# Loads issued from ScalarE's queue in a graph kernel, with six edge buffers, later node slots and a ring of five

## The diff under test

The edge loads and the zero stores of the attention, and the streamed operands of the layers, are issued by ScalarE; SyncE keeps the other stores and the loads of blocks. The attention has six edge buffers in place of four, and loads five chunks ahead. The node slots come one chunk later in both parts, while the loads of their sums stay where they were. The layers use five ring buffers in place of four.

```diff
+EDGES = 6
-WORK_COLS = 7000
+WORK_COLS = 9600
@@ node_slots
-        c = SUPER * g + STARTS[q] if n + 2 < BLOCKS else None
+        c = SUPER * g + STARTS[q] + 1 if n + 2 < BLOCKS else None
@@ layers, gpsimd (tensor likewise: u % RING)
-                    if u >= SLOTS:
-                        pool.wait_ge(s["summed"].sem, s["summed"].done(u - SLOTS))
-                    gather_chunk(pool, m, s, c, u % SLOTS, D, m.tables[w.l])
+                    if u >= RING:
+                        pool.wait_ge(s["summed"].sem, s["summed"].done(u - RING))
+                    gather_chunk(pool, m, s, c, u % RING, D, m.tables[w.l])
@@ layers, sync
             for w in sweeps:
-                table_done(sp, w.l)
-                sent = 0
-                while sent < STREAM:
-                    stream(w, sent)
-                    sent += 1
...
-                    while sent < min(STEPS, steps_done(c - SKIP) + STREAM):
-                        stream(w, sent)
-                        sent += 1
@@ layers, scalar
             for w in sweeps:
-                turns = 0
+                turns = sent = 0
+                table_done(act, w.l)
+                while sent < STREAM:
+                    stream(w, sent)
+                    sent += 1
...
                     keep(w, c)
                     if i is not None:
                         second(w, i)
+                    while sent < min(STEPS, steps_done(c - SKIP - 1) + STREAM):
+                        stream(w, sent)
+                        sent += 1
@@ attention
-        starts[n] = SUPER * g + STARTS[q] + 1 if n < BLOCKS - 2 else None
+        starts[n] = SUPER * g + STARTS[q] + 2 if n < BLOCKS - 2 else None
@@ attention, sync
-            for c in range(SLOTS):
-                load(c)
...
-                if c + SLOTS < CHUNKS:
-                    load(c + SLOTS)
                 after_store(c - 1)
-                if ZERO_FROM <= c < ZERO_FROM + BLOCKS:
-                    if c == ZERO_FROM:
-                        sp.wait_ge(s["zeros"].sem, 1)
-                    sp.dma_start(block_rows(m.adj, c - ZERO_FROM), m.zero_rows).then_inc(s["zeroed"], 16)
@@ attention, scalar
+            def load(c):
+                k = c % EDGES
+                if c >= EDGES:
+                    act.wait_ge(s["oht"].sem, s["oht"].done(c - EDGES))
+                    act.wait_ge(s["right"].sem, s["right"].done(c - EDGES))
+                    act.wait_ge(s["masked"].sem, s["masked"].done(c - EDGES))
+                    act.wait_ge(s["bwd"].sem, s["bwd"].done(c - EDGES))
+                first = window(act, m, c)
...
+            for c in range(EDGES - 1):
+                load(c)
             for c in range(CHUNKS + 1):
                 if c < CHUNKS:
                     own_side(c)
                     soften(c)
+                if c + EDGES - 1 < CHUNKS:
+                    load(c + EDGES - 1)
+                if ZERO_FROM <= c < ZERO_FROM + BLOCKS:
+                    if c == ZERO_FROM:
+                        act.wait_ge(s["zeros"].sem, 1)
+                    act.dma_start(block_rows(m.adj, c - ZERO_FROM), m.zero_rows).then_inc(s["zeroed"], 16)
                 if c - 1 in slot_at:
                     turned(slot_at[c - 1])
```

More of the change, by code:

```diff
@@ L977, in layers @@
 def layers(nc, m, a):
-    stack, block, s = phase(nc, "layers", rows0=None, rows1=None, rows2=None, rows3=None,
+    stack, block, s = phase(nc, "layers", rows0=None, rows1=None, rows2=None, rows3=None, rows4=None,
                             consts=0, onehot=0, summed=2, kept=2, store0=None, store1=None,
@@ L1052, in _ @@
             for w in sweeps:
-                table_done(sp, w.l)
-                sent = 0
-                while sent < STREAM:
-                    stream(w, sent)
-                    sent += 1
                 def chunk(c):
-                    nonlocal sent
                     i = w.slot_at(c)
@@ L1134, in chunk @@
                     u = w.chunk0 + c - SKIP
-                    k, parity, i = u % SLOTS, u % 2, w.slot_at(c)
+                    k, parity, i = u % RING, u % 2, w.slot_at(c)
                     def tiles(which, only=False):
@@ L1141, in tiles @@
                         return last
-                    pe.wait_ge(s[f"rows{k}"], 16 * TILES * (u // SLOTS + 1))
+                    pe.wait_ge(s[f"rows{k}"], 16 * TILES * (u // RING + 1))
                     pe.wait_ge(s["onehot"].sem, s["onehot"].done(u))
@@ L1230, in _, with stream @@
         def _(act):
+            def stream(w, d):
+                u = w.step0 + d
+                k, j, half = u % STREAM, d % BLOCKS, d // BLOCKS
+                act.wait_ge(s["streamed"].sem, s["streamed"].free(u))
+                act.dma_start(m.a_rows[:, k, :], m.adj[j * P:(j + 1) * P, half * HALF:(half + 1) * HALF]).then_inc(s[f"stream{k}"], 16)
+                act.dma_start(m.m_rows[:, k, :], block_rows(m.tables[w.l], j)).then_inc(s[f"stream{k}"], 16)
             def keep(w, c):
@@ L1280, in _ @@
             for w in sweeps:
-                turns = 0
+                turns = sent = 0
[3 more added lines that the diff above has]
+                    sent += 1
                 def chunk(c):
-                    nonlocal turns
+                    nonlocal turns, sent
                     i = w.slot_at(c)
@@ L1304, in attention @@
     stack, block, s = phase(nc, "attend", rows0=None, rows1=None, rows2=None, rows3=None, rows4=None,
-                            edges0=None, edges1=None, edges2=None, edges3=None, consts=0,
+                            edges0=None, edges1=None, edges2=None, edges3=None, edges4=None, edges5=None, consts=0,
                             oht=0, right=1, kinds=1, masked=0, red=0, leaky=0, xt=1, fwd=0, bwd=0, mt=1, diff=1,
@@ L1317, in attention @@
         g, q = divmod(n + 2, GROUP)
-        starts[n] = SUPER * g + STARTS[q] + 1 if n < BLOCKS - 2 else None
+        starts[n] = SUPER * g + STARTS[q] + 2 if n < BLOCKS - 2 else None
     slot_at = {c: n for n, c in starts.items() if c is not None}
-    assert len(slot_at) == BLOCKS - 2 and max(slot_at) < CHUNKS - 1
+    assert len(slot_at) == BLOCKS - 2 and max(slot_at) < CHUNKS
     def stored(eng, chunks):
@@ L1327, in edges_in @@
     def edges_in(eng, c):
-        eng.wait_ge(s[f"edges{c % SLOTS}"], 16 * loads * (c // SLOTS + 1))
+        eng.wait_ge(s[f"edges{c % EDGES}"], 16 * loads * (c // EDGES + 1))
     def rows_in(eng, c):
@@ L1358, in _ @@
         def _(sp):
[L1359 to L1374, removed]
             def window_out(c):
@@ L1415, in _ @@
                     message_out(slot_at[c - 2])
-                if c + SLOTS < CHUNKS:
-                    load(c + SLOTS)
                 after_store(c - 1)
-                if ZERO_FROM <= c < ZERO_FROM + BLOCKS:
-                    if c == ZERO_FROM:
-                        sp.wait_ge(s["zeros"].sem, 1)
-                    sp.dma_start(block_rows(m.adj, c - ZERO_FROM), m.zero_rows).then_inc(s["zeroed"], 16)
             window_out(CHUNKS - 1)
-            if CHUNKS - 2 in slot_at:
-                message_out(slot_at[CHUNKS - 2])
+            for c in (CHUNKS - 2, CHUNKS - 1):
+                if c in slot_at:
+                    message_out(slot_at[c])
             x1_out(BLOCKS - 2)
@@ L1437, in kinds_of @@
             def kinds_of(c):
-                k = c % SLOTS
+                k = c % EDGES
                 edges_in(pe, c)
@@ L1542, in other_side @@
                     dve.wait_ge(s["right"].sem, s["right"].done(c - 1))
-                nc.vector.tensor_tensor(m.one_hotT, m.dst_bc[:, c % SLOTS, :], m.window_ps[:, c:c + 1].to_broadcast([P, CHUNK]),
+                nc.vector.tensor_tensor(m.one_hotT, m.dst_bc[:, c % EDGES, :], m.window_ps[:, c:c + 1].to_broadcast([P, CHUNK]),
                                         ALU.is_equal).then_inc(s["oht"].sem, 1)
             def score_of(c):
-                k = c % SLOTS
+                k = c % EDGES
                 at, cols = score_at(c), TILES * HEADS
@@ L1569, in run_maxima @@
             def run_maxima(c):
-                k, cols = c % SLOTS, TILES * HEADS
+                k, cols = c % EDGES, TILES * HEADS
                 edges_in(dve, c)
@@ L1675, in _ @@
         def _(act):
+            def load(c):
+                k = c % EDGES
+                if c >= EDGES:
[4 more added lines that the diff above has]
+                first = window(act, m, c)
+                sem = s[f"edges{k}"]
+                act.dma_start(m.dst_bc[:, k, :], a["dst_edges"][c:c + 1].to_broadcast([P, CHUNK])).then_inc(sem, 16)
+                act.dma_start(m.right[:, k, :], m.right_dram[bass.ds(first, P)]).then_inc(sem, 16)
+                act.dma_start(m.e_featT[:, k, :], featT[c:c + 1].rearrange("o f e -> (o f) e")).then_inc(sem, 16)
+                act.dma_start(m.e_mask[:, k, :], mask[c:c + 1].rearrange("o p n -> (o p) n")).then_inc(sem, 16)
+                act.dma_start(m.flags[:, k, :], bass.AP(tensor=m.flag_dram.tensor, offset=m.flag_dram.offset + c * CHUNK,
```

(11 more changed lines are left out.)

## The program it belongs to

```python
def attention(h):                                   # h = relu(layernorm(x))
    f = (h @ W_n).reshape(N, 8, 32)
    el, er = einsum('nhd,hdt->nht', f, attn_l), einsum('nhd,hdt->nht', f, attn_r)
    em = einsum('ef,hft->eht', edge_attr_16, attn_m)
    e = einsum('eht,et->eh', el[src] + er[dst] + em, edge_attr_4) / 3
    e = where(e > 0, e, 0.2 * e)
    a = exp(e - segment_max(e, dst)[dst])
    return segment_sum(f[src] * (a / segment_sum(a, dst)[dst])[:, :, None], dst)
def sage(x, pW, pb, lW, lb, rW):
    mean = segment_sum(relu(x @ pW + pb)[src], dst) / max(degree, 1)
    out = mean @ lW + lb + x @ rW
    return out / max(norm(out), 1e-12)
x = x + attention(relu(layernorm(x)))
h = relu(layernorm(x))
h = silu(sage(h, *w0)); h = silu(sage(h, *w1)); h = sage(h, *w2)
return x + layernorm(h) * ln_w + ln_b
```

## Where the time went without the edit

| | before |
|---|---|
| median of three runs | 4175.96 us (4174.72 to 4181.31) |
| the profiled execution's own time | 4176.37 us |
| its span in the profile | 4174.2 us |
| busy: PE / DVE / ACT / POOL | 78% / 44% / 22% / 67% |
| gathers of the layers (line 465) | 1995, 947 ns each |
| gathers of the attention (line 465) | 784, 963 ns each |
| DMA, mean | 176 GB/s |

### Its profile

How to read it: one execution, slowest core, us unless ns; L and a number is a source line. 1 busy time by engine, 2 the same in 40 slices (tenths; PEclk the granted TensorE clock), 3 DMA queues, 4 the chain that set the end, 5 groups by cost and what they waited for, 6 DMA issues and landing times.

```text
span 4174.2 us, 44678 instructions
## 1 busy us (share of the span) xinstructions
PE 3236.4 (78%) x12346; PEld 2343.0 (56%) x12346; DVE 1824.4 (44%) x5284; ACT 928.0 (22%) x2552; POOL 2797.6 (67%) x2940
## 2 busy tenths in 40 slices
PE   3478888877778776888888768888997677878765
PEld 2356666655556664555565545565665455555554
DVE  3466666665656662223333312233333233354353
ACT  2223333333333330111111101111112111111111
POOL 0355565577777635777777757777777577777775
PEclk9778888888888888999999889999999899989987
DMA  4457777655556645666665456666654466666653
GB/s 128 132 173 221 216 228 231 195 160 157 166 152 167 175 130 165 187 191 191 188 196 158 139 155 187 186 192 184 192 176 138 144 191 198 193 200 199 189 149 109
DMA packets 446748, 733.15 MB, mean 176 GB/s; under 512 B 113464, under 2 KB 296773, under 8 KB 446500
## 3 DMA queue, kind: packets, MB, share of 16 engines
q0 software_dynamic: 139888, 388.79, 34.0%
q1 hardware_dynamic: 304704, 339.31, 25.5%
q10 hardware_dynamic: 1908, 2.19, 0.2%
HBM read 610.83 MB, written 119.15 MB: 175 GB/s over the span
## 4 chain that ended last, share of the span: by engine, by line
POOL 37%; issue 12%; PE 8%; DMA 3%; DVE 0%; ACT 0%; SPq 0%; POOLq 0%; DVEq 0%
POOL ring L465 37%; PE ps L1139 4%; DMA ring<-message_table,src_index 2%; PE ps L1087 2%; DMA block_sums<-message_sums 1%; PE ps L1123 1%; PE ps L1116 1%; PE ps L1156 1%; PE ps L548 0%; DMA message_sums<-sums_out 0%; DMA message_table<-block_msg 0%; DVE block_cube L654 0%; DVE block_inv_norm L656 0%; DVE block_o L1193 0%; SPq L1018 0%
## 5 line engine op out<-in xcount | busy, mean ns | idle before, releaser
L465 POOL DMA_INDIRECT ring<-message_table,src_index x1995 | 1889.6, 947 | 730.7 <-issue 601.6
L1139 PE MATMUL ps<-ring,one_hot 128*128 128x256 f32 x3990 | 1090.2, 426 | 344.9 <-DMA ring<-message_table,src_index 333.6
L1139 PEld LDWEIGHTS ps<-ring,one_hot 128*128 128x128 f32 x3990 | 830.7, 215 | 633.1 <-DMA ring<-message_table,src_index 445.8
L465 POOL DMA_INDIRECT ring<-attention_table,src_index x784 | 754.8, 963 | 415.6 <-issue 233.4
L1087 PE MATMUL ps<-attention_work 128*128 128x512 f32 x1176 | 549.8, 599 | 21.9 <-DMA attention_work<-message_table 21.9
L1193 DVE SCALAR_TENSOR_TENSOR block_o<-ps,inv_deg,root 128x256 f32<-128x256 f32 x147 | 71.0, 483 | 1036.2 <-PE ps L1116 1036.2
L1485 PE MATMUL ps<-ring,one_hot 128*128 128x265 f32 x1568 | 473.7, 451 | 12.7 <-issue 12.6
L1485 PEld LDWEIGHTS ps<-ring,one_hot 128*128 128x128 f32 x1568 | 336.9, 223 | 85.7 <-issue 25.0
L1087 PEld LDWEIGHTS ps<-attention_work 128*128 128x128 f32 x1176 | 226.1, 193 | 240.9 <-issue 205.3
L1174 DVE TENSOR_TENSOR one_hot<-ps,dst_rel 128x896 f32<-128x896 f32 x285 | 308.0, 1081 | 0.0
L1173 DVE TENSOR_SCALAR shift_mat<-ps,shift_by 128x128 f32<-128x128 f32 x282 | 97.7, 347 | 468.2 <-PE ps L1156 424.1
(11 more groups left out here) (162 smaller groups left out, 3230.7 us busy)
## 6 DMA issues: line engine op xcount, KB each, us to landing
attention_work<-dense_adjacency SPq DMA_DIRECT2D x294, 256.0 KB, 3.2
attention_work<-in_dst_edges SPq DMA_DIRECT2D x112, 448.0 KB
attention_work<-message_table SPq DMA_DIRECT2D x294, 128.0 KB, 3.7
message_sums<-sums_out SPq DMA_DIRECT2D x285, 128.0 KB
ring<-message_table,src_index POOLq DMA_INDIRECT x1995
dense_adjacency<-root SPq DMA_DIRECT2D x49, 512.0 KB, 5.0
message_table<-block_msg SPq DMA_DIRECT2D x147, 128.0 KB, 2.8
block_sums<-message_sums SPq DMA_DIRECT2D x123, 128.0 KB, 3.5
```

The costliest lines, as they stand in the source:

```text
L465: pool.indirect_dma_start(m.ring[:, k, t, 0:cols], None, table, bass.IndirectOffsetOnAxis(ap=m.src[:, at:at + 1], axis=0)).then_inc(s[f"ro ...
L1139: last = nc.tensor.matmul(m.ps[:, 6 + parity, 0:D], m.one_hot[:, parity, t, :], m.ring[:, k, t, 0:D], start=(t == 0), stop=(only and t == ...
```

## Expected

It took GpSimd's gathers to bound the layers and edge-placing chunks, and the TensorE-VectorE chain the other attention chunks. Terms: 4176 + 34 (late copy) - 8 (lead) - 5 (fifth buffer) = 4197 us; predicted 4195, range 4160 to 4225.

## Timing with the edit

The edit cost 0.83% of the run time.

| | before | after |
|---|---|---|
| median | 4175.31 us (4165.70 to 4181.31) | 4203.72 us (4196.83 to 4244.73) |
| ratio | | 1.0083, 95% interval 1.0056 to 1.0110 |
| the profiled execution's own time | 4176.37 us | 4196.09 us |
| its span | 4174.2 us | 4193.9 us |

The change made the kernel slower, by 28 us (0.68%) by the medians and by 0.83% by the ratio. The ratio is the larger because two of the ten runs after, of 4231.64 and 4244.73 us, had a mean granted TensorE clock of 0.80 and 0.79, where the others had 0.87 to 0.88. The profiled execution lies at the fast end of its runs, so the two traces account for only 19.7 us.

What follows compares the result with a forecast made beforehand.

Steps and rivals of the forecast that it cites:

- The step that said where the change can matter: Attention chunks placing no edges: GpSimd waits 132.7 us for the ring (250 to 800 us); only there can much move.
- The stall per node: Attention, ScalarE: 3.95 us of issue ahead of copy block_hT, against 2.65 us slack, makes the copy about 1.3 us late.
- its price: Attention: about 26 node chunks outside the gather-bound stretch, each charged 1.3 us, lose 34 us.
- the later slots: Attention: a chunk more of lead hides VectorE's 7.6 us wait for a block's sums and input; 8 us in the sum.
- The two terms left to cancel: Attention: the gain from earlier keys at the start and the loss from a longer tail were estimated to cancel.
- The ring of five in the layers: Layers: the fifth buffer removes 1.8 us a sweep, about 5 us in three.
- The sum: Whole kernel: 4176 + 34 - 8 - 5 = 4197 us; chance 0.55 of slower by over 0.2%.
- The way to the other side: Attention: issue under 2.65 us, projection undelayed, faster start; ends near 4158 us; chance 0.28 for faster by over 0.2%.
- The second queue: Experiments' rival, whole kernel: loads on another queue slow gathers and stores; copy-first kernel at 4195 us or more; no chance given.

## Afterwards

### Why the prediction was right in its direction, and which terms were off

**The main cause.** The kernel became slower because ScalarE issues a chunk's five loads and zero store ahead of the copy (block_hT) that the attention's projection on TensorE needs. Each engine runs its list in order, so the 4.07 us of issuing delayed the copy behind it. TensorE waited for the copy 46 times, 1.36 us on average (62.5 us, against 0.9 us before). With that copy alone moved ahead of the transfers, the kernel took 4144.0 us where the change took 4203.7 and the kernel before 4169 to 4175. With the changed kernel's attention loads and zero stores put back on SyncE's queue it took 4146.3 us. Moving these transfers to ScalarE and changing nothing else took 4214.6 us.

**The step that said where the change can matter held.** The prediction held that only the attention chunks in which GpSimd waits for a free ring buffer can move much. The trace lost 29 us between chunks 5 and 51 (8.3 us ahead of the kernel before, then 20.8 behind). Over the next 60 chunks, where GpSimd's gathers and placements set the pace for most of the way, it lost 0.4 us more (21.2 behind at the last). The waits for the copy were not smaller there, but free. TensorE's waits from 800 to 1400 us of the changed kernel say so:

```profile
PE ps L1429 <- DMA ring<-attention_table,src_index: 48.6, 17, 6.5
...
PE ps L1482 <- ACT block_hT L1706: 33.9, 21, 3.0
```

TensorE waited 33.9 us for the copy and 48.6 us for gathered rows, where before it had waited 114.8 us for the rows and nothing for the copy: one wait took the place of the other.

**The stall per node was right, its price was not.** The prediction set 3.95 us of issue against 2.65 us of slack and got 1.3 us a node; 1.36 us was measured. It then charged 26 nodes at that price, 34 us. Against the kernel with the copy moved ahead, the change lost 46.8 us over chunks 6 to 51 alone, with 19 nodes in them, and little elsewhere. Half is the wait (24.1 us in 19 waits, 1.27 us each). The other half, 22.3 us, is the same 1960 matmuls taking longer: 445.84 us of busy time against 423.50 with the copy first, at a mean granted clock of 0.83 against 0.85. Of this, 9.4 us lie on the projection itself, right behind the wait: its 76 matmuls kept TensorE busy for 45.57 us against 36.15. TensorE's waits for VectorE's scores in this stretch are the same in both (73.4 and 72.8 us), so of TensorE's waits only those for the copy differ. In the same chunks of all six traces, the three in which the copy is late have 446 to 452 us of busy time and a clock of 0.82 to 0.83, the other three 424 to 433 us and 0.84 to 0.85. A wait that is charged at its own length misses the slower matmuls that came with it. The Trainium skill, in "TensorE: Matmul & The Clock Gate", part 1, says that the array's clock is throttled by default and released by activity; these traces agree, in that the kernels with more waiting had the lower granted clock. That the stall itself, and not its timing against other waits, lowered the clock was not tried apart.

**What the later slots win is not settled.** A chunk more of lead for a block's sums was taken to save 7.6 us, the waits read between 250 and 800 us. With the attention's slots alone put back, the copy being late in both, the last chunk came at 1589.3 us, not at 1573.2: 16.1 us later. Of this, 5.3 us are only moved into the tail behind it (41.1 us with the later slots, 35.8 without). The 10.8 us that are left are the difference of two single traces; the medians show none of it, 4203.67 against 4203.72 us.

**The two terms left to cancel nearly did.** The load of the keys no longer queues behind twenty loads and is issued at 166.2 us in place of 183.4; the attention's chunk 5 came 8 to 9 us earlier. The tail from the last chunk to the first gather of the layers grew from 35.6 to 41.1 us, since the last slot now lies in the last chunk; with the slots put back it was 35.8.

**The ring of five in the layers won nothing, but the layers won 7 us.** The prediction took a fifth buffer to save 1.8 us a sweep, about 5 us in three. The waits for the ring stayed (2.4 us), and the first sweep's gathers took 830.0 us from the first one's start to the last one's, against 829.9 before: they follow each other at GpSimd's own pace. What fell are the hand-overs between the sweeps (52.8 us of waiting for the table, 57.4 before) and the tails. Inside the sweeps a wait of TensorE for a block's sums went, 127.4 us before and 4.1 after, and its wait for gathered rows rose by just that, from 333.6 to 460.7 us. Whether the later slots removed it, or the streamed operands' leaving SyncE's queue, was not tried apart. Here, where TensorE is not the bottleneck, a wait removed turned into another.

**The sum.** By the traces: 9 us won by the keys, 16 by the slots and 7 in the layers, 46 lost by the order and 5 by the tail, 19 us slower, where the traces stand 19.7 us apart and the medians 28. The prediction had 21 us, 34 lost and 13 won, where the traces show 51 lost and 32 won. The direction came from the right mechanism; that the sum is so close is luck, since a loss and gains that were each too small offset each other. By the medians the order alone costs more, 59.7 us between the change and the kernel with the copy ahead, where these two traces stand 43.9 us apart. The way to the other side that it named, that ScalarE issues in less than the 2.65 us of slack, did not come about: the issue took 4.07 us, against 3.95 on SyncE.

**The second queue.** That two queues would disturb each other can be set aside for the attention: with the copy first, two queues gave 4144.0 us, one gave 4146.3. In the layers the streamed operands stayed on ScalarE in both, and their move was not tried alone; the four kernels with it, the later slots and the ring of five spent 2577.9 to 2581.7 us there, the two without 2586.4 and 2586.6. The Trainium skill, in "DMA: Bandwidth & Descriptors", section "Issuing engines are not separate DMA queues", says that transfers of all engines run on the same 16 DMA engines, and that spreading them only saves the issuer's time. The runs agree, in that the second queue gained nothing beyond the intervals. The issue time was taken off SyncE, without a gain, and put on ScalarE, ahead of a copy that TensorE waited for.

### What to carry to other kernels

Before moving transfers to a compute engine's queue, find the instruction that follows them on that engine, and compare the issue time with the slack between that instruction and its reader; here 4 us of issue met 2.65 us of slack. Put the short instruction that another engine waits for first, and the transfers behind it: that alone was worth 46 us of the attention by the traces and 60 us by the medians. A stall on TensorE costs more than its length if the granted clock falls with it: here 24.1 us of waits came with 22.3 us of longer matmuls. A change that mixes gains and a loss is best split, since the whole (0.7 to 0.8% slower) hid a kernel 0.6 to 0.7% faster than the one before.

### What the runs showed of the hardware that was not expected

The issue of the same transfer is not equally long on the two engines. The load of run_flags took 1.29 us to issue on ScalarE's queue (the median of 112 chunks after), and 0.87 us on SyncE's (before); the other four loads took 0.34 to 0.45 us by their medians on either. Why is not shown.
